# Channel mix's second product as three fp32r products, and attention's reciprocal by a seed and one Newton step

### What does this kernel compute?

```python
# x: (8, 512, 256) fp32; a layer norm gives xn, then two branches are added to x
def attn_branch(x):                                  # RWKV block, C = 256, H = 1024
    x = ln(x)
    xm = mix(x, att_time_mix, att_combined_mix)
    k = exp(minimum(xm @ Wk.T, 60)); v = xm @ Wv.T; r = xm @ Wr.T
    # per channel, over t:  y = (a + eu*k*v) / (b + eu*k);  a = ed*a + k*v;  b = ed*b + k
    x = x + (sigmoid(r) * wkv(k, v)) @ Wo.T
    x = ln(x)
    xm = mix(x, ffn_time_mix, ffn_combined_mix)
    k = square(relu(xm @ Fk.T))                      # 256 -> 1024
    return x + sigmoid(xm @ Fr.T) * (k @ Fv.T)       # 1024 -> 256: "the second product"
def moe_branch(x):                                   # 16 experts choose 256 of the 4096 tokens each
    ...                                              # router, top-k, gelu FFN 256 -> 1024 -> 256, weighted mean
out = x + attn_branch(xn) + moe_branch(xn)
```

### Which lines change?

- The second product of the channel mix goes from one fp32 matmul to three fp32r matmuls. ScalarE writes the square of the hidden slice twice, as fp32r (`hh`) and as fp32, and VectorE subtracts the two to get the low part (`hl`, `hidden_low`). Three buffers each hold `hh` and `hl`; the fp32 slices have two buffers in place of four.
- The weight Fv, halved, is split too: ScalarE writes the high part with scale 0.5 and VectorE the low part. The halving on VectorE and the copy by DMA go away.
- In `wkv` the reciprocal on VectorE is replaced: ScalarE computes 1/sqrt(den) and squares it (`seed`), and VectorE does one Newton step, r' = -(den*r - 2)*r up to sign, of which the last factor goes into the product that follows. ScalarE gets `Abs_reciprocal_sqrt` and, at the end of a pass, a one-column `Exp` (`table_of_exp`).
- The `hidden_low` calls stand between the steps of `wkv`, after `mix1`, and for the last sequence between the one-hot tables. ScalarE's `mix_in` moves to slices 1, 3, 4 and 5, the fourth search total from slice 6 to 5, and the index matmuls from slices 4 and 5 to slices 5, 6 and 7.

The diff, with semaphore declarations and some waits left out:

```diff
@@ -36,9 +36,11 @@
 MAG_BITS = 31
-TOTALS = (1, 2, 4, 6)
+TOTALS = (1, 2, 4, 5)
+INPUTS = (1, 3, 4, 5)
 STEPS = 5
-DVE_PASS = 29
+DVE_PASS = 28
+LOWS = (2, 7, 12)
@@ -93,7 +95,7 @@
         junk = sb("junk", [P, T], BF16)
-        hr = [sb(f"h{i}", [P, T]) for i in range(4)]
+        hr = [sb(f"h{i}", [P, T]) for i in range(2)]
@@ -106,12 +108,14 @@
-        taken[0] = 5120
+        taken[0] = 0
         y_h, y_l, xm1_h, xm1_l = (round_take(CC * T).rearrange("p (c t) -> p c t", c=CC) for _ in range(4))
         wproj_h, wproj_l = (round_take(5 * CC * C).rearrange("p (w c o) -> p w c o", w=5, c=CC) for _ in range(2))
+        assert taken[0] == CC * F * 2 + FF * C * 2 + CC * CAP * 2
         xm2_h, xm2_l = (round_take(CC * T).rearrange("p (c t) -> p c t", c=CC) for _ in range(2))
         wfk_h, wfk_l = (round_take(CC * H).rearrange("p (c o) -> p c o", c=CC) for _ in range(2))
-        wfv = round_take(HF * C).bitcast(F32).rearrange("p (f o) -> p f o", f=HF)
+        wfv_h, wfv_l = (round_take(HF * C).rearrange("p (f o) -> p f o", f=HF) for _ in range(2))
+        hh, hl = ([round_take(T) for _ in range(3)] for _ in range(2))
@@ -149,6 +153,7 @@
         bp = take(CC * (T + 1)).rearrange("p (c t) -> p c t", c=CC)
+        rcp = bp[:, :, 1:T + 1]
...
@@ -466,7 +471,7 @@
                 power2(g)
-            pool.wait_ge(den_ready, 1)
+            pool.wait_ge(scales_used, 1)
             for i in range(4):
@@ -610,16 +615,29 @@
+            def seed(b):
+                act.wait_ge(den_ready, b + 1)
+                A.activation(rcp, den, ACT.Abs_reciprocal_sqrt).then_inc(square_ready, 1)
+                act.wait_ge(square_ready, b + 1)
+                A.activation(rcp, rcp, ACT.Square).then_inc(recip_ready, 1)
+            def table_of_exp():
+                A.activation(warm[:, 1:2], prm[:, FIRST, 0:1], ACT.Exp)
             def ffn(b, between):
                 for f in range(HF):
+                    if f >= 2:
+                        after(act, hl_ready, b * HF + f - 1)
                     if f >= 3:
-                        after(act, h_used, b * HF + f - 3)
+                        after(act, h_used, b * HF + f - 2)
                     act.wait_ge(fk_done, b * HF + f + 1)
-                    A.activation(hr[f % 4][:, :], K_[:, f % 2, :], ACT.Relu).then_inc(relu_done, 1)
+                    A.activation(hr[f % 2][:, :], K_[:, f % 2, :], ACT.Relu).then_inc(relu_done, 1)
                     act.wait_ge(relu_done, b * HF + f + 1)
-                    A.activation(hr[f % 4][:, :], hr[f % 4][:, :], ACT.Square).then_inc(hh_ready, 1)
+                    A.activation(hh[f % 3], hr[f % 2][:, :], ACT.Square)
+                    A.activation(hr[f % 2][:, :], hr[f % 2][:, :], ACT.Square).then_inc(hh_ready, 1)
                     between(f)
@@ -667,15 +685,20 @@
                 logits(b - 2)
+                if b == 2:
+                    seed(0)
+                    table_of_exp()
             xm1_high(1)
+            act.wait_ge(fv_in, 16)
+            for i in range(2):
+                f = slice(i * HF // 2, (i + 1) * HF // 2)
+                A.activation(wfv_h[:, f, :], raw_fv[:, f, :], ACT.Copy, scale=0.5).then_inc(fv_high, 1)
             act.wait_ge(z_ready, 7)
             logits(5)
-            act.wait_ge(fv_halved, 1)
-            A.dma_start(wfv, raw_fv).then_inc(fv_placed, 16)
             norm2(0, None)
@@ -689,10 +712,14 @@
                 def between(f):
-                    if more and 3 <= f < 3 + 2 * CC:
-                        if f == 3:
+                    if f == 2:
+                        seed(b)
+                    if more and f in INPUTS:
+                        if f == INPUTS[0]:
                             act.wait_ge(xm2_ready, CC * b)
-                        mix_in(b + 1, 1 - k, f - 3)
+                        mix_in(b + 1, 1 - k, INPUTS.index(f))
+                    if f == HF - 1:
+                        table_of_exp()
...
@@ -835,7 +862,12 @@
                 for m in range(CC):
-                    last = M.matmul(O_[:, m, :], wfv[:, f, m * P:(m + 1) * P], hr[f % 4][:, :], start=(f == 0), stop=(f == HF - 1))
+                    o = slice(m * P, (m + 1) * P)
+                    M.matmul(O_[:, m, :], wfv_h[:, f, o], hh[f % 3], start=(f == 0), stop=False)
+                    M.matmul(O_[:, m, :], wfv_l[:, f, o], hh[f % 3], start=False, stop=False)
+                pe.wait_ge(hl_ready, b * HF + f + 1)
+                for m in range(CC):
+                    last = M.matmul(O_[:, m, :], wfv_h[:, f, m * P:(m + 1) * P], hl[f % 3], start=False, stop=(f == HF - 1))
                 last.then_inc(h_used, 1)
@@ -870,11 +902,10 @@
                     if not search:
-                        if f == 4:
+                        if f == 5:
                             tail_ids()
-                            tail_permute(0)
-                        elif f == 5:
-                            tail_permute(1)
+                        elif f >= 6:
+                            tail_permute(f - 6)
                     elif last_of(b + 1, NSEQ):
...
@@ -1205,6 +1236,12 @@
+            def hidden_low(b, f):
+                dve.wait_ge(hh_ready, b * HF + f + 1)
+                if f >= 3:
+                    after(dve, h_used, b * HF + f - 2)
+                V.tensor_tensor(hl[f % 3], hr[f % 2][:, :], hh[f % 3].bitcast(F32), ALU.subtract).then_inc(hl_ready, 1)
             def clamp(b):
@@ -1225,41 +1262,57 @@
                     count()
                 for c in range(CC):
                     scan(ap, c, kv)
-                if not search:
+                if search:
+                    hidden_low(b - 1, 0)
+                else:
                     second_variance(2)
                 for c in range(CC):
-                    ins = ch.step(V.scalar_tensor_tensor(den[:, c, :], ek[:, c, :], first[:, c:c + 1], bp[:, c, 0:T], ALU.mult, ALU.add))
+                    ins = V.scalar_tensor_tensor(den[:, c, :], ek[:, c, :], first[:, c:c + 1], bp[:, c, 0:T], ALU.mult, ALU.add)
+                ins.then_inc(den_ready, 1)
                 if search:
                     decide(b, 0)
                     if tail:
                         threshold()
                     else:
                         count()
+                    hidden_low(b - 1, 1)
                 ch.join()
                 for c in range(CC):
                     ch.step(V.scalar_tensor_tensor(num[:, c, :], kv[:, c, :], first[:, c:c + 1], ap[:, c, 0:T], ALU.mult, ALU.add))
+                if search:
+                    hidden_low(b - 1, 2)
                 if search and not tail:
                     decide(b, 1)
                     count()
                 ch.join()
                 if not search:
                     scales(2)
-                    V.memset(warm[:, :], 0.0).then_inc(den_ready, 1)
-                ch.step(V.reciprocal(den, den))
+                    V.memset(warm[:, 0:1], 0.0).then_inc(scales_used, 1)
+                dve.wait_ge(den_ready, b + 1)
+                dve.wait_ge(recip_ready, b + 1)
+                ch.step(V.tensor_tensor(den, den, rcp, ALU.mult))
                 dve.wait_ge(th_ready, b + 1)
                 ch.step(V.scalar_tensor_tensor(num, th, 1.0, num, ALU.add, ALU.mult))
+                if search:
+                    hidden_low(b - 1, 3)
+                ch.join(behind=1)
+                ch.step(V.scalar_tensor_tensor(den, den, 2.0, rcp, ALU.subtract, ALU.mult))
                 if tail:
                     choose()
                 elif search:
                     decide(b, 2)
                     count()
+                if search:
+                    hidden_low(b - 1, 4)
                 ch.join()
-                ch.link(V.scalar_tensor_tensor(kv, num, 0.5, den, ALU.mult, ALU.mult))
+                ch.link(V.scalar_tensor_tensor(kv, num, -0.5, den, ALU.mult, ALU.mult))
                 V.tensor_copy(y_h[:, :, :], kv).then_inc(y_ready, 1)
                 if tail:
                     positions()
                 elif search:
                     decide(b, 3)
+                if search:
+                    hidden_low(b - 1, 5)
             def choose():
@@ -1359,13 +1412,15 @@
             normalise(6)
-            dve.wait_ge(fv_in, 16)
-            V.tensor_scalar(raw_fv, raw_fv, 0.5, None, ALU.mult).then_inc(fv_halved, 1)
             norm2(0, False)
             ch.link(V.memset(x3p[:, :, T + 1:T + 2], 0.0))
+            for i in range(2):
+                dve.wait_ge(fv_high, i + 1)
+                f = slice(i * HF // 2, (i + 1) * HF // 2)
+                V.scalar_tensor_tensor(wfv_l[:, f, :], raw_fv[:, f, :], 0.5, wfv_h[:, f, :].bitcast(F32), ALU.mult, ALU.subtract).then_inc(fv_low, 1)
             mix2(0)
@@ -1376,6 +1431,8 @@
                     mix1(b + 1, 1 - k)
+                hidden_low(b - 1, 6)
+                hidden_low(b - 1, 7)
                 norm2(b, True)
@@ -1402,14 +1459,20 @@
```

(20 more changed lines are left out.)

### What does the profiler show before the change?

How to read it: one execution, slowest core, us unless ns; L and a number is a source line. 1 busy time by engine, 2 the same in 40 slices (tenths; PEclk the granted TensorE clock), 3 DMA queues, 4 the chain that set the end, 5 groups by cost and what they waited for, 6 DMA issues and landing times.

```text
span 652.4 us, 9966 instructions
## 1 busy us (share of the span) xinstructions
PE 586.8 (90%) x3314; PEld 465.2 (71%) x3314; DVE 533.8 (82%) x848; ACT 349.8 (54%) x568; POOL 211.5 (32%) x159
## 2 busy tenths in 40 slices
PE   1647799999999999999999996999999999999991
PEld 0523465776766766867767754678999999999991
DVE  5789459799798798897997998975988888888860
ACT  3286635365445453553654433436677677777750
POOL 1436110321222203203212212022566656657443
PEclk9979799999999999999999999899999999999996
DMA  7552310010010100100100100528678878878612
GB/s 265 188 163 72 133 53 1 1 64 2 26 40 0 64 0 0 64 0 0 64 0 24 40 1 0 193 32 298 210 194 236 256 197 252 235 201 278 200 25 32
DMA packets 36133, 66.97 MB, mean 103 GB/s; under 512 B 7440, under 2 KB 30224, under 8 KB 31504
## 3 DMA queue, kind: packets, MB, share of 16 engines
q1 hardware_dynamic: 29568, 56.74, 25.4%
q0 software_dynamic: 6144, 8.65, 7.5%
q10 hardware_dynamic: 400, 1.31, 0.6%
HBM read 52.54 MB, written 13.11 MB: 101 GB/s over the span
## 4 chain that ended last, share of the span: by engine, by line
PE 61%; DVE 20%; issue 8%; ACT 4%; POOL 2%; DMA 2%; SPq 0%; DVEq 0%; ACTq 0%; POOLq 0%
PE pair L838 13%; PE pair L268 12%; PE pair L270 11%; PE pair L269 11%; DVE arena L1213 5%; DVE arena L1231 1%; DVE arena L1205 1%; PE pair L932 1%; DVE gates L1088 1%; DVE arena L1223 1%; PE pair L961 1%; PE pair L848 1%; PE pair L924 1%; PE pair L910 1%; PE pair L916 1%
## 5 line engine op out<-in xcount | busy, mean ns | idle before, releaser
L268 PE MATMUL pair<-rounded 128*128 128x256 f32 (+1 forms) x640 | 207.1, 324 | 0.2 <-DVE rounded L1439 0.2
L270 PE MATMUL pair<-rounded 128*128 128x256 f32 (+1 forms) x640 | 195.4, 305 | 0.0
L269 PE MATMUL pair<-rounded 128*128 128x256 f32 (+1 forms) x640 | 195.0, 305 | 0.0
L447 POOL TENSOR_TENSOR rounded<-arena,rounded 128x512 fp32r<-128x512 f32 (+1 forms) x44 | 71.6, 1638 | 271.9 <-DVE rounded L1258 167.7
L268 PEld LDWEIGHTS pair<-rounded 128*128 128x128 f32 x640 | 122.6, 192 | 8.5 <-issue 4.9
L269 PEld LDWEIGHTS pair<-rounded 128*128 128x128 f32 x640 | 122.7, 192 | 8.2 <-issue 4.5
L270 PEld LDWEIGHTS pair<-rounded 128*128 128x128 f32 x640 | 122.3, 191 | 5.6
L838 PE MATMUL pair<-h,rounded 128*128 128x512 f32 x256 | 118.9, 592 | 0.0
L732 ACT ACTIVATE arena<-pair,arena 128x256 f32<-128x256 f32 x128 | 53.7, 471 | 56.5 <-PE pair L270 56.5
L620 ACT ACTIVATE h<-pair 128x512 f32<-128x512 f32 x64 | 38.2, 597 | 80.6 <-PE pair L270 79.6
L838 PEld LDWEIGHTS pair<-h,rounded 128*128 128x128 f32 x256 | 47.8, 189 | 38.4 <-issue 34.6
(11 more groups left out here) (188 smaller groups left out, 965.6 us busy)
## 6 DMA issues: line engine op xcount, KB each, us to landing
zT<-in_fc SPq DMA_DIRECT2D x32, 1024.0 KB, 6.9
zT<-in_x SPq DMA_DIRECT2D x16, 256.0 KB, 4.7
token_rows<-arena SPq DMA_DIRECT2D x8, 512.0 KB, 3.0
arena<-in_x SPq DMA_DIRECT2D x8, 512.0 KB, 3.6
y<-arena SPq DMA_DIRECT2D x8, 512.0 KB, 2.9
arena<-in_fc_b SPq DMA_DIRECT2D x16, 128.0 KB, 4.0
arena<-in_w_proj SPq DMA_DIRECT2D x1, 1280.0 KB, 7.3
arena<-in_w_fk SPq DMA_DIRECT2D x1, 1024.0 KB, 6.8
```

What stands on the lines that cost most here:

```text
L268: nc.tensor.matmul(o, wh, xh, start=start, stop=False)
L269: nc.tensor.matmul(o, wh, xl, start=False, stop=False)
L270: return nc.tensor.matmul(o, wl, xh, start=False, stop=stop)
L447: G.tensor_tensor(lo, v, hi.bitcast(F32), ALU.subtract).then_inc(done, 1)
```

### How long did it take before?

| what | value |
|---|---|
| time, median of three runs | 655.33 us (654.8 to 655.53) |
| the profiled execution's own time / its span | 654.22 us / 652.4 us |
| busy share of the span: TensorE, VectorE, ScalarE, GpSimd | 90%, 82%, 54%, 32% |
| one pass of the loop, 253.8 to 298.7 us | 44.9 us: TensorE busy 43.9, VectorE 39.6, ScalarE 22.1, GpSimd 9.4 |
| just after the loop, 395 to 420 us | 25.0 us: TensorE busy 19.6, VectorE 22.5, ScalarE 11.3, GpSimd 3.6 |
| granted TensorE clock, whole run / in that pass | 0.973 / 1.00 |

### Did it help?

Change in run time: +1.9%.

The kernel takes 667.9 us (666.97 to 668.98), median of four runs, against 655.36 us: ratio 1.0192, 95% interval 1.0175 to 1.0209, so slower by 12.5 us (1.9%) where the forecast was 651 us, faster. The profiled spans are 665.8 and 652.4 us. TensorE has less work after the change (577.3 us busy for 586.8), VectorE about the same (537.5 for 533.8), ScalarE more (418.5 for 349.8); none of these shares tells of a loss.

| start of | before | after | share of the 13.4 us |
|---|---|---|---|
| first k*v product of the loop | 95.8 | 95.6 | -0.2 |
| last k*v product of the loop (six passes later) | 364.9 | 361.0 | -3.8 |
| high part of the last y | 386.8 | 381.6 | -1.2 |
| statistics of the last norm | 393.0 | 394.7 | +6.9 |
| last one-hot table | 424.6 | 431.4 | +5.1 |

The account below looks back on a forecast made before the run. The prediction took TensorE and VectorE to bound each other in the loop. Terms of -3.6 us in the loop, -3.5 us ahead and +2.5 us behind summed to about -4.6 us, 650.7 us; it predicted 651 us, 643 to 658.

Parts of the forecast that it names:

- the part behind the loop: After the loop: five subtractions ahead of the one-hot tables' end cost 3.7 us, fewer slices give some back; +2.5 us.
- The step ahead of the loop: Before the loop: replacing the first sequence's reciprocal saves about 4 us, less ScalarE's splitting of Fv; -3.5 us.
- The loop: In the loop: 0.6 us off each of six passes, -3.6 us, with TensorE and VectorE bounding each other.
- the last two slices behind y: End of each loop pass, ahead of the next key product: these slices become 0.7 us shorter.
- The rival that was named: Subtractions behind y, stretched by GpSimd's splits, make every pass 0.7 us longer; tail cost whole, 660 us; slower given 0.18.

### Why was the prediction wrong?

**The main cause.** The kernel became 12.5 us slower because of where some of its operations stand in the streams behind the loop. With three such places changed and nothing else, it takes 655.88 us in place of 667.9, 0.2% above the kernel before (ratio 1.0019, interval 1.0003 to 1.0036). That it is then level and not faster is what the low-part subtractions cost wherever they stand: with none of them at all it took 639.81 us in one run, 16.1 us less again (in the traces 15.2 us, of which 9.1 us lie ahead of the last pass's k*v product and 6.1 us behind it). The three pieces:

- The sixth low-part subtraction of the last pass (0.7 us) stands on VectorE behind 4.8 us of list positions that no one needs yet. TensorE's stream has the matmul with that low part ahead of attention's last output, so TensorE waited 4.06 us and then ran on at a granted clock of 0.53, nearly all at the lower of its two levels (1.2 GHz), for the next 5.5 us. With this one line moved, the wait and the low clock behind it were gone, and the kernel took 662.29 us, 5.6 us less; the run does not part the wait from the clock.
- Two slices of the channel mix and two subtractions stand between the index matmuls and the first index list, which came 14.4 us behind the last one-hot table for 8.9 us before. TensorE, out of other work, waited 9.03 us for the first expert's rows. With the old order here, one slice later than before the change, the kernel took 664.02 us, 3.9 us less. The list then came 9.6 us behind the table, but the gather was held further, by the store of the gates.
- The last sequence's first subtraction stands in VectorE's stream ahead of the one-hot tables' 4.43 us multiplication, and needs a square that comes over TensorE and ScalarE from the last norm: VectorE, which is on the chain there, waited 2.65 us. With this moved too the rest of the 12.0 us came back, 2.5 us (12.0 less 5.6 and 3.9); no run moved it alone.

**The step that failed: the part behind the loop.** The forecast charged five subtractions of 0.74 us for the one-hot tables, gave something back for fewer slices, and put 2.5 us down. From the last y on the changed kernel lost 18.6 us (5.2 us ahead there, 13.4 us behind at the end). The subtractions' own price was about right, 0.60 to 0.69 us each. What was missing was their place: in program order a cheap operation costs what stands ahead of it to the engine that waits for it. The forecast had no term for the last pass, where the list positions stand ahead of the sixth subtraction; in the steady passes only a short step of the search stands there. Moving the index matmuls to later slices was counted as a gain. But the path there ran over the gather, which TensorE's work had hidden until then (its transposes followed without a wait before the change).

**The step ahead of the loop failed too.** The forecast took 3.5 us off, for a 6.55 us reciprocal that becomes two passes of 1.2 us. Nothing was won (the loop's first product started at 95.6 us for 95.8). VectorE waited 1.90 us for the seed, which comes after a table load of 1.28 us and two activations on ScalarE. Then the Newton passes took 1.75 and 2.28 us and the next product 2.29 us, where they take 1.22 us in the loop: GpSimd split weights at the same time, and its four subtractions took 6.90 us for 4.94 before. No run took GpSimd's work away there. The reciprocal ran beside the same four subtractions before the change and took its 6.55 us as everywhere. The Trainium skill states the rule for this in "GPSIMD Engine Reference", section 1, Specifications: GpSimd's access to SBUF is shared with VectorE, and they get in each other's way when the VectorE instruction has two inputs from SBUF. The trace agrees: the reciprocal reads one input and was not stretched, the operations that replaced it read two and were. For the table load "ScalarE: Activation LUTs", section What ACT_TABLE_LOAD costs, of the Trainium skill has about 1283 ns, with a drain of about 1380 ns on top. The trace agrees with the first, 1.28 us at each load, and not with the second: the activation behind the load starts 1.29 us after the load does (47.36 and 48.65 us).

**The loop came out as forecast, but not for the reason given, so the agreement is luck.** The forecast took 3.6 us off six passes, for the last two slices behind y; 3.8 us came. It said that VectorE and TensorE bound each other before the change. With the new reciprocal alone VectorE had 6.6 us less work in a pass (32.95 for 39.57; 4.1 us of it the reciprocal's, nearly all the rest two mixing operations that no longer met GpSimd) and the pass stayed at 44.8 us: VectorE's length did not bound it, TensorE's stream did. The new products took 2.3 us of a pass off TensorE's busy time (41.5 for 43.8). With the same products and no subtractions on VectorE (the low-part product then has the high part again) a pass was 42.7 us, so 2.1 us came through. With the subtractions it was 43.8 us, or 44.6 us in passes where TensorE's clock was granted at 0.96. TensorE's waits for the search's counts from VectorE rose from 3.2 to 9.0 us over five passes, and were 4.9 us with no subtractions. So the subtractions (39.6 us of VectorE's work in a pass for 34.4 without them) made TensorE wait, and took back more than half of what the products had won.

**The rival that was named** (subtractions stretched by GpSimd, every pass 0.7 us longer) is not what made the kernel slower, though the stretch is there: one subtraction a pass took 2.24 us for 0.68, and the mixing operation behind it then ran unstretched, 0.74 us for 2.25, so the pass lost little by it, and the passes got shorter.

**The reciprocal by itself was worth 3.4 us** (652.19 us alone in the kernel before, ratio 0.9951, interval 0.9933 to 0.9969), all of it from the last sequence on: there the reciprocal had stood on the chain, and y came 4.0 us earlier. In the trace 1.9 us of that were left at the last norm, as TensorE's stream then set its start. The three-product form with its splits cost the rest, 15.7 us on top (667.9 less 652.19).

**What stays open.** The experts took 1.3 us longer in the profile, of which TensorE's clock right behind its long wait (0.50 for 2.2 us) is the only sign seen; no run tested it alone. Why some passes are granted 0.96 and others 1.00 was not tried. With the three places changed, one more of the kind is left: the last sequence's sixth subtraction stands ahead of the gates' arithmetic, waits 2.91 us there for its square, and the store of the gates then holds the first gather, for which TensorE waits 2.46 us. No run moved it.

### What carries over to other kernels?

When work is added to an engine that runs in order, price its place and not only its length: ask for each new operation what stands ahead of it, who waits for it, and what stands behind that waiter, and do this for the first and the last pass on their own, as their order differs from the steady one. Before a gain on one engine is counted, see whether taking work off the other moves the pass at all; a short run with the suspected work left out tells it. Work that hides a transfer is not free to move: after it has been moved ahead, the transfer stands on the path.

### What did the runs show of the hardware?

- A VectorE reciprocal of 128x1024 took 6.55 us with GpSimd at work beside it and without. Operations of the same size with two SBUF inputs went from 1.22 to 2.29 us, and GpSimd's subtractions from 4.94 to 6.90 us for four. A slow operation that leaves the neighbour alone can be worth as much as two fast ones that do not.
- A GpSimd copy of two numbers per partition took 0.19 us alone and 0.36 to 1.26 us beside a VectorE operation with two SBUF inputs, here on the path to the first gather.
- After TensorE had been idle for 4.06 us its granted clock was 0.53 over the next 5.5 us, the lower level, 1.2 GHz, for nearly all of it; in that stretch eight transposes took 1.91 us, and 1.03 us where the wait was gone.
